# Zero rows written at a place from a register, and routing operations spread over the attention's steps

### What does this kernel compute?

```python
x = x + tanh(g_xattn[1]) * L1_xattn(layernorm(x), ctx, mask)      # 16 heads of 64, causal
x = x + tanh(g_ffn[1]) * L1_ffn(layernorm(x))

def L1_ffn(x):                                                    # E = 8, TOP_K = 2
    scores = softmax(x @ gate_w.T + gate_b)
    topk_scores, topk_idx = top_k(scores, 2)
    dispatch = einsum('bsk,bske->bse', topk_scores, one_hot(topk_idx, 8))
    for i in range(8):
        wi = w_flat[:, i:i + 1]                                   # w_flat: dispatch, flattened
        h = relu(einsum('nd,hd->nh', x_flat * wi, w1[i]) + b1[i])
        y = einsum('nh,dh->nd', h, w2[i]) + b2[i]
        out = where(wi > 0, y, out)
```

### What was edited?

The zero fill of all tiles is left out; only eight tiles behind the regions are filled, and regions are one tile longer. Once the counts of rows are known, 128 zero rows are written behind each expert's last row, at a place read into a register, four experts by SyncE's queue and four by ScalarE's. The first tile's load waits for these writes. In the attention's steps, the routing's operations on VectorE go one by one between the two halves of the mask with minimum and of the sum with reciprocal; scatters go one a step; the exponentials, the normalization of the input, the weighing and the ranks get other places in their engines' orders.

```diff
-REGION = B * S // 128
+REGION = B * S // 128 + 1
...
-                n = REGION + 1
-                part = slice(n * e, n * e + n) if isinstance(e, int) else bass.ds(n * e, n)
-                sp.dma_start(k.slots[1][part].rearrange('t s c -> s t c'), rows(k.zero_row[:, :], n)).then_inc(k.zeros_in_slots, 16)
-            sp.wait_ge(zero_row_set, 1)
...
             experts_share(0)
+            sp.wait_ge(zero_row_set, 1)
+            sp.dma_start(k.slots[1][E * REGION:].rearrange('t s c -> s t c'), rows(k.zero_row[:, :], E)).then_inc(k.zeros_in_slots, 16)
...
+        def put_pad(queue, e):
+
+            if e < 2:
+                queue.wait_ge(pads_known, 1)
+            at = queue.value_load(pad_at[0:1, e:e + 1], min_val=0, max_val=128 * (REGION * E - 1))
+            queue.dma_start(slots_dram.rearrange("t s c -> (t s) c")[bass.ds(at, 128), :], k.zero_row[:, :]).then_inc(pads_set, 16)
...
+            for e in range(0, E, 2):
+                put_pad(sp, e)
             sp.wait_ge(plan_ready, 2)
...
                 if tile == 0:
+                    sp.wait_ge(k.zeros_in_slots, 16)
+                    sp.wait_ge(pads_set, 16 * E)
                     sp.wait_ge(scattered, 16 * B)
...
# TensorE, step(b)
-                if b % GB == 0 and b >= 2 * GB:
-                    ranks(g - 1)
...
                 turn_probs(b, 1)
...
+                if b % GB == 0 and g >= 1:
+                    ranks(g - 1)
...
# ScalarE, step(b)
-                if ahead:
-                    norm(b + 2)
...
-                if stage == 0 and g >= 1:
-                    take_ranks(g - 1)
...
                 if stage == 2 and g >= 0:
+                    exponentials(b + 1, 0)
                     take_logits(g)
+                if stage == 0 and g >= 1:
+                    exponentials(b + 1, 0)
+                    take_ranks(g - 1)
...
-                if stage == 1 and g >= 0:
-                    for s in range(2):
-                        row(GB * g + s)
+                if b + 3 < B:
+                    norm(b + 3)
...
+                if stage == 0 and g >= 1:
+                    for s in range(GB):
+                        weigh(GB * (g - 1) + s)
                 if stage == 1 and g >= 0:
-                    for s in range(2, GB):
+                    for s in range(GB):
                         row(GB * g + s)
                 if stage == 2 and g >= 0:
+                    tails(g)
                     route_exponentials(g)
-                    tails(g)
-                if stage == 3 and g >= 0:
-                    for s in range(GB):
-                        weigh(GB * g + s)
...
+            for e in range(1, E, 2):
+                put_pad(act, e)
...
# GpSimd, step(b)
+                    if g == 0 and stage == 1 and r >= 0:
+                        deviations(GROUPS + r)
+                    if g == 1 and stage and r >= 1:
+                        scatter(GB * (r - 1) + stage - 1)
+                    if g == 1 and stage == 0 and r >= 2:
+                        scatter(GB * (r - 2) + GB - 1)
...
-                if stage == 0 and g >= 0:
-                    deviations(GROUPS + g)
-                if stage < 2 and g >= 1:
-                    for s in range(2 * stage, 2 * stage + 2):
-                        scatter(GB * (g - 1) + s)
...
-            for s in range(2):
-                scatter(GB * (GROUPS - 2) + s)
+            scatter(B - 2 * GB - 1)
             deviations(2 * GROUPS - 1)
-            for s in range(2, GB):
-                scatter(GB * (GROUPS - 2) + s)
-            for b in range(B - GB, B):
+            for b in range(B - 2 * GB, B):
                 scatter(b)
...
# VectorE: find_low (mask, then minimum) and invert (sum, then reciprocal)
+                if b >= 2:
+                    route_between(b - 1, 2 * g)
                 dve.wait_ge(masked, U * b + g + 1)
...
+                if b >= 2 and g < U - 1:
+                    route_between(b - 1, 2 * g + 3)
+                elif b >= 2:
+                    route_between(b, 1)
                 dve.wait_ge(total_ready, U * b + g + 1)
...
+            def route_between(b, place):
+                g, stage = b // GB - 1, b % GB
+                if stage == 0 and g >= 1:
+                    if place == 0:
+                        chosen_probs(g - 1)
...
+                if stage == 1 and g >= 0 and place == 4:
+                    centres(GROUPS + g)
...
+                if stage == 3 and g >= 0:
+                    if place == 1:
+                        sums_and_first_key(g)
+                    if place == 2:
+                        first_pick(g)
+                    if place == 3:
+                        mark_first(g)
...
-            dve.wait_ge(routed, OPS * GROUPS)
+            dve.wait_ge(routed, OPS * GROUPS - 1)
+            V.tensor_copy(pad_at[:, :], run[:, :]).then_inc(pads_known, 1)
```

More of the change, by code:

```diff
@@ L642, in second_layer_phase @@
         run = t.sb("run", [128, E])
+        pad_at = t.sb("pad_at", [128, E], I32)
         counts, tiles, spare, ends = (t.sb(n, [128, E]) for n in ("counts", "tiles", "spare", "ends"))
@@ L679, in second_layer_phase @@
         plan_own, plan_ready = t.sem("plan_own"), t.sem("plan_ready")
+        pads_known, pads_set = t.sem("pads_known"), t.sem("pads_set")
         tile_in, tile_out = [t.sem(f"tile_in{i}") for i in range(R)], [t.sem(f"tile_out{i}") for i in range(R)]
@@ L1020, in step @@
                 if stage == 2 and g >= 0:
+                    exponentials(b + 1, 0)
                     take_logits(g)
+                if stage == 0 and g >= 1:
+                    exponentials(b + 1, 0)
+                    take_ranks(g - 1)
                 if ahead:
                     take_q(b + 2, 0)
-                if following:
+                if following and (stage % 2 or g < 0 or (stage == 0 and g == 0)):
                     exponentials(b + 1, 0)
@@ L1059, in _ @@
                 take_q(n // 2, n % 2, bank)
+            norm(2)
             for g in range(U):
@@ L1135, in step @@
             def step(b):
+                r, stage = b // GB - 1, b % GB
                 for g in range(U):
@@ L1145, in step @@
                     add_base(b + 2)
-                g, stage = b // GB - 1, b % GB
                 if b == 2:
@@ L1150, in step @@
                     nc.gpsimd.tensor_copy(k.rowbuf[:, :, D], k.ids[:, :]).then_inc(route_set, 1)
-                    pool.wait_ge(k.zeros_in_slots, 16 * E)
                     pool.wait_ge(route_set, 4)
-                if stage == 0 and g >= 0:
-                    deviations(GROUPS + g)
-                if stage < 2 and g >= 1:
-                    for s in range(2 * stage, 2 * stage + 2):
-                        scatter(GB * (g - 1) + s)
             pool.wait_ge(k.route_in, 16 * 10)
@@ L1246, in _, with top_logit, sums_and_first_key @@
             it, it_next = rows(k.iota8[:, :], GB), rows(k.iota8_next[:, :], GB)
+            def top_logit(g, lg):
+                V.tensor_reduce(top[:, :], lg, AX, ALU.max).then_inc(routed, 1)
             def shifted_logits(g, lg):
-                V.tensor_reduce(top[:, :], lg, AX, ALU.max).then_inc(routed, 1)
                 dve.wait_ge(routed, OPS * g + 1)
                 V.tensor_tensor(pr[:, :, :], lg, wide(top[:, :], E), ALU.subtract).then_inc(routed, 1)
-            def first_pick(g):
+            def sums_and_first_key(g):
                 dve.wait_ge(e_ready, g + 1)
@@ L1256, in first_pick, with mark_first, without_first @@
                 V.scalar_tensor_tensor(out=key[:, :, :], in0=pr[:, :, :], scalar=1.0, in1=it, op0=ALU.is_lt, op1=ALU.add).then_inc(routed, 1)
+            def first_pick(g):
                 dve.wait_ge(routed, OPS * g + 4)
                 V.tensor_reduce(i1[:, :], key[:, :, :], AX, ALU.min).then_inc(routed, 1)
-            def without_first(g):
+            def mark_first(g):
                 dve.wait_ge(routed, OPS * g + 5)
                 V.tensor_tensor(onehot[:, :, :], it, wide(i1[:, :], E), ALU.is_equal).then_inc(routed, 1)
+            def without_first(g):
                 dve.wait_ge(routed, OPS * g + 6)
@@ L1269, in second_largest, with below_second, second_key, second_pick @@
                 V.tensor_reduce(m2[:, :], rest[:, :, :], AX, ALU.max).then_inc(routed, 1)
+            def below_second(g):
                 dve.wait_ge(routed, OPS * g + 8)
                 V.tensor_tensor(key[:, :, :], rest[:, :, :], wide(m2[:, :], E), ALU.is_lt).then_inc(routed, 1)
-            def second_pick(g):
+            def second_key(g):
                 dve.wait_ge(routed, OPS * g + 9)
                 V.tensor_tensor(key[:, :, :], key[:, :, :], it_next, ALU.add).then_inc(routed, 1)
+            def second_pick(g):
                 dve.wait_ge(routed, OPS * g + 10)
@@ L1287, in mark_uses, with chosen_probs @@
                 V.tensor_tensor(uses[:, 0:GB, :], it, wide(chosen[:, :], E), ALU.is_equal).then_inc(routed, 1)
-            def find_weights(g):
```

(96 more changed lines are left out.)

### What did one profiled run look like?

One profiled execution on the slowest core, in us unless ns is written; L12 is line 12 of the kernel. 1 busy time (PEld: TensorE's weight loads), 2 busy tenths in 40 slices (PEclk: granted clock), 3 DMA queues, 4 the chain that ended last, 5 costly groups with the idle time before them and its releaser, 6 DMA issues. The chain is left out here.

```text
span 670.3 us, 14908 instructions
## 1 busy us (share of the span) xinstructions
PE 565.2 (84%) x4549; PEld 456.0 (68%) x4550; DVE 386.7 (58%) x1058; ACT 369.5 (55%) x1164; POOL 357.7 (53%) x363
## 2 busy tenths in 40 slices
PE   5688898889379999899997598999798798735996
PEld 3455565555265877899995487989688697624995
DVE  5566766668327310234323679897976987641664
ACT  4777877779035266334335456675456655521663
POOL 4854555455022772254554679884576668331444
PEclk9898988889679999899999799998898988955999
DMA  3156654559951178322214022533322310012231
GB/s 98 44 147 190 188 148 129 146 143 274 259 183 68 52 287 326 136 76 72 63 53 127 0 96 96 189 112 141 127 79 79 118 48 28 1 38 88 77 96 41
DMA packets 51610, 78.14 MB, mean 117 GB/s; under 512 B 7538, under 2 KB 40178, under 8 KB 48338
## 3 DMA queue, kind: packets, MB, share of 16 engines
q1 hardware_dynamic: 45186, 56.33, 28.2%
q10 hardware_dynamic: 2592, 12.78, 4.8%
q0 software_dynamic: 3776, 8.31, 3.7%
HBM read 38.63 MB, written 41.37 MB: 119 GB/s over the span
## 5 line engine op out<-in xcount | busy, mean ns | idle before, releaser
L446 POOL TENSOR_TENSOR att_probs<-att_probs,att_inv 128x512 f32<-128x512 f32 x64 | 66.4, 1039 | 64.4 <-DVE att_inv L517 64.3
L373 ACT ACTIVATE att_probs<-att_sc_ps,att_low 128x128 f32<-128x128 f32 x256 | 89.9, 379 | 2.5 <-DVE att_low L497 2.1
L1128 POOL TENSOR_TENSOR lay_probs<-lay_probs,lay_low 128x512 f32<-128x512 f32 x64 | 66.5, 1040 | 29.1 <-DVE lay_low L1221 28.6
L1133 POOL TENSOR_TENSOR lay_probs<-lay_probs,lay_inv 128x512 f32<-128x512 f32 x64 | 67.5, 1054 | 24.9 <-DVE lay_inv L1228 24.6
L244 PE MATMUL att_sc_ps<-att_kT,att_qT 128*128 128x512 f32 x128 | 75.6, 681 | 2.1 <-issue 1.2
L1763 POOL DMA_INDIRECT outs<-ffn_y,ffn_xin x39 | 37.6, 965 | 56.3 <-DVE ffn_y L1848 53.0
L1226 DVE TENSOR_REDUCE lay_total<-lay_probs 128x4 f32<-128x512 f32 x64 | 43.5, 680 | 31.8 <-ACT lay_probs L958 31.2
L1688 ACT ACTIVATE kept_kv<-ffn_bank 128x512 f32<-128x512 f32 x56 | 32.8, 597 | 49.8 <-PE ffn_bank L1568 36.6
L253 PEld LDWEIGHTS att_t_ps<-kept_ident,att_probs 128*128 128x128 f32 x256 | 32.4, 150 | 37.6 <-issue 27.5
L512 DVE COPY att_pT<-att_t_ps 128x512 f32<-128x512 f32 x64 | 43.8, 684 | 23.2 <-PE att_t_ps L253 23.1
L497 DVE TENSOR_REDUCE att_low<-att_sc_ps 128x4 f32<-128x512 f32 x64 | 44.2, 691 | 22.3 <-PE att_sc_ps L244 20.1
(11 more groups left out here) (276 smaller groups left out, 1329.5 us busy)
## 6 DMA issues: line engine op xcount, KB each, us to landing
slots<-kept_zero_row SPq DMA_DIRECT2D x8, 2184.5 KB, 11.3
kv<-kept_kv ACTq DMA_DIRECT2D x12, 1024.0 KB
kept_kv<-kv SPq DMA_DIRECT2D x12, 1024.0 KB, 4.8
kept_wup<-in_up SPq DMA_DIRECT2D x16, 256.0 KB, 5.2
kept_wdn<-in_down SPq DMA_DIRECT2D x16, 256.0 KB, 5.3
kept_kv<-slots SPq DMA_DIRECT2D x23, 128.5 KB, 2.1
ffn_xin<-slots SPq DMA_DIRECT2D x39, 65.0 KB, 1.9
slots<-in_padding SPq DMA_DIRECT2D x8, 260.0 KB, 4.2
```

Of the source, the lines that this page charges most:

```text
L373: last = nc.scalar.activation(p[:, hh, :], src[:, hh, :], ACT.Exp, bias=low[U * q + g][:, hh:hh + 1], scale=-1.0, accum_out=total[U * q + ...
L446: nc.gpsimd.tensor_tensor(p, p, wide(inv[U * q + g][:, :], S), ALU.mult).then_inc(probs_ready, 1)
L1128: nc.gpsimd.tensor_tensor(p, p, wide(low[U * (b % 2) + g][:, :], S), ALU.subtract).then_inc(shifted, 1)
L1133: nc.gpsimd.tensor_tensor(p, p, wide(inv[U * (b % 2) + g][:, :], S), ALU.mult).then_inc(probs_ready, 1)
```

### How fast was the old version?

| | before |
|---|---|
| time, median of 3 runs (lowest to highest) | 679.13 us (674.47 to 680.45) |
| profiled execution: time, span | 672.14 us, 670.3 us |
| granted TensorE clock, mean of the span | 0.912 |
| busy share: PE, DVE, ACT, POOL | 84%, 58%, 55%, 53% |
| chain that ended last: PE, DVE, POOL, issue, ACT, DMA | 21%, 11%, 5%, 4%, 4%, 1% |
| all DMA packets | 78.14 MB, mean 117 GB/s |
| second attention, first score mask to last sum | 371.5 to 577.7 us |

### What did the forecast say?

The prediction took the second attention to be bound by in-order engines waiting for one another, none of them full. It summed 679.13 - 13 (spread routing) - 1 (end) = 665 us, with 654 to 679 as the range.

### Faster or slower?

New time over old: 0.9366, so faster.

| | before | after |
|---|---|---|
| time, median (lowest to highest) | 676.8 us (672.15 to 680.45, 4 runs) | 633.82 us (631.64 to 635.32, 4 runs) |
| ratio, 95% interval | | 0.9366 (0.9294 to 0.9438) |
| span of the profiled execution | 670.3 us | 633.5 us |
| granted TensorE clock, mean of the span | 0.912 | 0.945 |
| all DMA packets | 78.14 MB | 62.35 MB |

The account below looks back on a forecast made before the run.

Parts of the forecast that it names:

- the fill was given nothing: First attention: the full fill writes 17.5 MB, but transfers hold only 1% of the chain, so no gain was forecast.
- The spread of the routing: Second attention: routing work stays but is spread; half of 10 us a group expected back, 13 us in all.
- 5 us a group over not quite three groups: Second attention: of 13.9 us a group above plain steps, about 4 stay as matmuls; half the other 10 comes back.
- The end: End of the routing: one scatter less gives 1 us; the eight zero-row writes cost nothing or up to 1 us.
- One scatter less: At the end, one scatter less ahead of the last deviations was to give 1 us.
- the zero rows' writes: Eight writes beside the last scatter, whose landing takes 2.69 us, were to cost nothing or up to 1 us.
- The way to be slower: Small operations between mask and minimum lengthen every VectorE step by 0.5 us; with register loads, 686 us; slower by over 1%: 0.09.

### Why was the prediction wrong?

**The step that failed: the fill was given nothing.** The prediction gave the 17.5 MB that are no longer written in the first attention no gain at all, because transfers hold 1% of the chain of waits. But the chain of the kernel before starts only at 357.55 us of 670.3: its shares add up to 46% (21 + 11 + 5 + 4 + 4 + 1), and the first attention, up to 175.9 us, is not in it at all. For that stretch the view of waits had the answer, 14.0 us of TensorE's waits for context loads and 13.3 us for the last weights; the prediction did not use it. The same holds after: 23 + 10 + 6 + 4 + 4 + 1 = 48%. What the runs showed in place of nothing is 29.2 us ahead of the second attention, 21.3 in the first attention and 7.9 behind it. That the kernel came out faster, as forecast, is owed for the larger part to this term. (The fill is 17.9 MB and not 17.5: a KB of the page is 1024 bytes. With 1.05 MB that stay and 1.05 MB written at the end, that is the 15.8 MB by which the packets fell.)

**The main cause of the outcome is the fill that went away.** With the zero change alone the kernel took 643.93 us against 681.31, 37.4 us less. The fill's eight DMAs of 2184.5 KB stood in SyncE's queue between the context loads, and every second load was issued some 6 us into a write that takes 11.3 us. Such a load landed only 0.1 to 0.2 us after that write, in up to 6.2 us instead of 2.0, and TensorE waited for it. With the same fill cut in two, one half behind each context load, the first attention was as short (155.7 us) as without the fill, so neither the bytes nor a place behind them cost anything there; what was left of a write when a load was issued did. With the fill issued from ScalarE's queue and sooner ahead of the loads, the kernel took 644.9 us; the attention ended at 163.7 us instead of 185.3 with the fill in SyncE's queue on the same chip, and there too each such load landed within 0.2 us after its fill.

The second cost of the fill is at the last weights, whose loads stand behind its last part. Without it, the wait ahead of the experts fell from 13.3 to 5.0 us: the last of these loads was issued at 152.93 us, 1.7 us ahead of the attention's last row, and not at 182.75, which is 6.9 us behind that row. Cutting the fill in two left 13.2 us of this wait, the other queue 6.0, so here the queue does matter.

The Trainium skill, "DMA: Bandwidth & Descriptors", section "Queues, rings and completion order", says that each DMA engine takes a ring's descriptors in order and goes round robin between queues in packets. The trace agrees with the first half: a load in the fill's own queue landed only behind the fill. It does not bear out the second half as a way past a fill: a load from SyncE's queue, issued 7.4 us into a fill of 12.1 us from ScalarE's, landed 0.2 us after it. Why it did was not tried.

**The spread of the routing: right mechanism, smaller size.** 13 us were forecast, 10.2 came (214.2 to 204.0 us for the second attention), and with the spread alone the whole kernel gained 7.5 us (673.86 against 681.31). The term that was too large is 5 us a group over not quite three groups. The steps from 4 to 8 took 47.66 us instead of 53.64, 6.0 less; the steps from 8 to 12 took 51.02 instead of 54.94, 3.9 less; from there to the last row it was 45.8 against 44.9 us, so the last group gave nothing back. The other 1.2 us lie ahead of step 4.

**The end: wrong sign.** One scatter less was to give 1 us, and the zero rows' writes were to cost up to 1. From the last row to the last scatter's issue the kernel gained 0.3 us (19.6 to 19.3). But the stretch from the last row to the first tile's load grew from 22.45 to 26.85 us. The eight writes of 128.5 KB go out beside the last four scatters, and the last scatter lands in 7.33 us instead of 2.69. Zero rows without the spread: 8.00 us; spread without the zero rows: 2.84. So the writes at the end cause it. The load waits for these writes as well, and the last of them lands within 0.2 us of the scatter.

**The way to be slower did not come.** The prediction's rival was that small operations between mask and minimum lengthen VectorE's chain; the second attention as a whole took 204.0 us and not 214.2.

**What is left open.** The 1.8 us less in the expert tiles are TensorE's busy time (52.20 to 50.38 us from the first tile's load on), and its granted clock stayed at 0.50 for 11.85 us from that load before and for 7.35 us after. Why the clock rose sooner was not tried. The profiled execution of before, 672.14 us, was a quick one; its gain of 36.8 us in span is less than the 43 us of the medians. On the chip on which the parts of the change were run alone the fill cost more (29.6 and 13.9 us, not 21.3 and 8.3), so its price changes from chip to chip or run to run. The fill itself took longer to land there (12.7 us in the middle, against 11.3), and so did the loads issued into it (up to 7.2 us, against 6.2); why it took longer was not tried.

### What carries over to other kernels?

Before a share of the chain is used, see where the chain starts: shares that add up to half the span say nothing of the other half, and there the waits of the engine that should be busy have to be asked for. A long DMA that nobody waits for is not free when small loads with a deadline are issued while it is under way: cut it so that little of it is left when the next load is issued, or leave out what is not needed. Another queue alone is not shown to help such loads. And a little of the same work moved to where everything waits for it is dear: 16.8 MB less ahead of the second attention went with 29 us, and 1.05 MB beside the last scatters cost 4.4.

### What did the runs show of the hardware?

A small VectorE operation can take five times its time beside GpSimd. In the kernel after, a comparison of 128x32 takes 0.19 us behind the attention, where GpSimd is idle, and 1.09 us in the attention. The timelines (start us, us) of VectorE

```profile
492.60 1.09 DVE L1297 TENSOR_TENSOR lay_key<-lay_rest,lay_m 128x32 f32<-128x32 f32 x1
...
494.80 0.65 DVE L1301 TENSOR_TENSOR lay_key<-lay_key,kept_iota_next 128x32 f32<-128x32 f32 x1
```

and of GpSimd

```profile
492.58 1.05 POOL L1148 TENSOR_TENSOR lay_probs<-lay_probs,lay_inv 128x512 f32<-128x512 f32 x1
494.36 1.04 POOL L1143 TENSOR_TENSOR lay_probs<-lay_probs,lay_low 128x512 f32<-128x512 f32 x1 [0.73 <-DVE lay_low L1235]
```

show both ending 0.05 to 0.06 us after GpSimd's operation ends (493.69 against 493.63, 495.45 against 495.40). The Trainium skill, "SBUF — State Buffer", section "SBUF: two separate sides", says that a VectorE operation with two inputs from SBUF and a GpSimd operation that reads SBUF lock each other out of a shared pair of ports; these rows agree. It may be a part of why the spread gave 10.2 and not 13 us, since spreading does not shorten such operations; no run took it apart.
